# The last chunk's closing layers in halves of its tokens, and new slots for the side pieces

**Profiler page.** The page is one execution under the profiler, slowest core; times in us unless marked ns, Lnnn a source line. Parts: engine busy times, 40 slices in busy tenths (PEclk is TensorE's granted clock), DMA queues, the critical chain, the costliest instruction groups (busy, mean ns, idle before and its releaser), DMA issues.

```text
span 2201.9 us, 29349 instructions
## 1 busy us (share of the span) xinstructions
PE 1915.9 (87%) x9526; PEld 1336.4 (61%) x9526; DVE 2094.1 (95%) x2701; ACT 1557.9 (71%) x2407; POOL 1850.6 (84%) x1510
## 2 busy tenths in 40 slices
PE   7779798998989899897988979899897989989795
PEld 5346475765648566574765648566574756647564
DVE  4899999999999999999999999999999999999991
ACT  5666777768677776867778677776867767686641
POOL 4687898978989798997989889898898979898871
PEclk8899999999999999999999999999999999999898
DMA  4211212222122222212222222222212122221210
GB/s 155 61 60 44 86 52 62 72 68 87 55 76 64 67 73 65 90 53 66 64 69 82 61 75 70 60 71 69 84 56 71 58 77 73 63 82 51 74 45 10
DMA packets 103896, 149.86 MB, mean 68 GB/s; under 512 B 10936, under 2 KB 53568, under 8 KB 103616
## 3 DMA queue, kind: packets, MB, share of 16 engines
q1 hardware_dynamic: 103744, 147.99, 22.0%
HBM read 138.78 MB, written 9.18 MB: 67 GB/s over the span
## 4 chain that ended last, share of the span: by engine, by line
DVE 40%; PE 26%; issue 15%; POOL 12%; ACT 6%; DVEq 0%; DMA 0%; POOLq 0%; SPq 0%; ACTq 0%
DVE hrows L613 22%; DVE y L625 12%; POOL bu L987 8%; PE hT L374 5%; PE moe_ps L589 4%; PE side_ps L541 3%; PE side_ps L550 3%; DVE pre_ps L689 3%; PE side_ps L486 3%; PE pre_ps L460 2%; ACT dA_ps L793 1%; POOL hid L1154 1%; PE pre_ps L445 1%; PE pre_ps L437 1%; POOL xs L1082 1%
## 5 line engine op out<-in xcount | busy, mean ns | idle before, releaser
L987 POOL TENSOR_TENSOR bu<-xs,bbc 128x1024 f32<-128x1024 f32 x512 | 1222.9, 2394 | 137.1 <-DVE hrows L613 125.5
L793 ACT ACTIVATE dA_ps<-dt,alog_s 128x512 f32<-128x512 f32 x992 | 677.3, 688 | 474.2 <-DVE hrows L613 468.8
L374 PEld LDWEIGHTS hT<-ident,hrows 128*128 128x128 f32 x4096 | 496.7, 146 | 417.5 <-DVE y L625 157.9
L374 PE MATMUL hT<-ident,hrows 128*128 128x128 f32 x4096 | 619.0, 284 | 144.1 <-DVE y L625 142.1
L625 DVE SCALAR_TENSOR_TENSOR y<-hT,cT,y 128x512 f32<-128x512 f32 x960 | 699.0, 728 | 32.4 <-PE hT L374 30.0
L613 DVE TENSOR_TENSOR_SCAN hrows<-dA_ps,carry,bu 128x512 f32<-128x512 f32 x496 | 629.1, 1272 | 0.0
L613 DVE TENSOR_TENSOR_SCAN hrows<-dA_ps,bu 128x512 f32<-128x512 f32 x496 | 598.7, 1212 | 3.9 <-ACT dA_ps L793 3.4
L568 PE MATMUL moe_ps<-xnT,m1w 128*128 128x512 f32 x512 | 247.1, 605 | 30.0 <-ACT hid L959 30.0
L589 PE MATMUL moe_ps<-m2w,hid 128*128 128x256 f32 x1024 | 239.4, 379 | 0.0
L589 PEld LDWEIGHTS moe_ps<-m2w,hid 128*128 128x128 f32 x1024 | 190.8, 190 | 23.9
L1154 POOL TENSOR_TENSOR hid<-hid,grow 128x512 f32<-128x512 f32 x128 | 169.8, 1332 | 1.0 <-DMA grow<-g_rows 1.0
(11 more groups left out here) (192 smaller groups left out, 2436.6 us busy)
## 6 DMA issues: line engine op xcount, KB each, us to landing
bbc<-b_rows SPq DMA_DIRECT2D x256, 256.0 KB, 3.3
grow<-g_rows SPq DMA_DIRECT2D x128, 256.0 KB, 3.4
m1w<-in_m SPq DMA_DIRECT2D x128, 128.0 KB, 2.0
xn<-in_x SPq DMA_DIRECT2D x16, 512.0 KB, 5.0
xres<-in_x SPq DMA_DIRECT2D x16, 512.0 KB, 5.0
out_y<-hres SPq DMA_DIRECT2D x15, 512.0 KB, 3.2
win_s<-in_win SPq DMA_DIRECT2D x1, 1024.0 KB
f_s<-in_f SPq DMA_DIRECT2D x2, 512.0 KB, 5.3
```

Of the source, the lines that this page charges most:

```text
L374: t = pe.transpose(hT[i % NHT][:, g * P:(g + 1) * P], hrows[:, (q * G + g) % NH, j * P:(j + 1) * P], ident[:, :])
L793: act.activation(dA_tile(s), dt[c % 2][:, g, :], ACT.Exp, scale=nega[:, g, n:n + 1]).then_inc(s_dA, 1)
L987: pool.tensor_tensor(bu[i % NBU][:, :, :], xs[c % 2][:, 2 * half:2 * half + 2, :], bbc[q % NBB][:, :].unsqueeze(1).to_broadcast([P, 2, T]) ...
```

**Starting point.**

| quantity | value |
|---|---|
| median of 3 runs | 2204.45 us |
| profiled execution, its own time | 2203.69 us |
| its span in the trace | 2201.9 us |
| busy, PE / DVE / ACT / POOL | 1915.9 / 2094.1 / 1557.9 / 1850.6 us |
| PE and DVE busy in 2150 to 2170 us | 11.13 and 3.96 of 20 us |
| PE and DVE busy in 2170 to 2202 us | 18.63 and 5.40 of 32 us |
| DVE busy in 830 to 960 us | 128.22 of 130 us |

**Computes.**

```python
xn = _layernorm(x)                                   # x: (8, 1024, 256)
# Mamba: state of 16 for each of 512 channels, a scan over 1024 tokens
xs, z = split(xn @ in_proj.T); xs = silu(conv4(xs) + conv_b)
dt = softplus(xs @ x_proj[:16].T @ dt_proj.T + dt_b); Bm, Cm = ...
h_t = exp(dt * A) * h_{t-1} + dt * Bm * xs           # for each n of 16
y = sum_n(h_t * Cm) + D * xs
h = (y * silu(z)) @ out_proj.T
# the closing layers of a chunk ("post")
h = ln1(h + xn)
f = leaky_relu(h @ ffn_w1.T + b1) @ ffn_w2 + b2
attn = ln2(f + h)
# experts: top 2 of 8
moe = sum_e gate_e * (gelu(xn @ w1_e + b1_e) @ w2_e + b2_e)
out = x + attn + moe
```

**Patch.** The last chunk's closing layers are taken out of the per-chunk streams and written as `tail()` on each engine, in two halves of 256 tokens. The halves use eight banks among them: `half_bank` for the turned activations and the second feed-forward product, `layer_bank` for the first product, two column blocks to a bank. The `y` transposes and projections go half by half as well. The last norms run on two token tiles at a time, and the final multiply and add of both halves are on VectorE; each half is stored when it is done. Beside that, the slots of many side pieces move by one to three, in all chunks; the sum of the gates on VectorE moves from slot 10 to slot 18, while GpSimd's product with it stays at slot 16. The diff is cut to its core.

```diff
-        S_INP, S_DT, S_SOFT, S_SKIP = (5, 9, 16, 23), (35, 38, 39, 41), 44, (43, 46, 48, 50)
-        S_GT, S_GELU = (23, 25), 25
+        S_INP, S_DT, S_SOFT, S_SKIP = (5, 9, 16, 23), (33, 35, 38, 41), 44, (43, 46, 48, 50)
+        S_GT, S_GELU = (22, 25), 25
         S_OWN = tuple(S_GELU + LA + 1 + i for i in range(2))
-        S_YT, S_OUT, S_F1, S_F2 = (6, 7, 15, 17), (11, 9, 20, 22), (36, 37, 40, 42), (44, 46, 48, 51)
-        S_M1, S_GATE, S_M2 = (5, 7, 10, 12, 13, 15, 17, 18), (27, 31, 32, 37, 37, 40, 46, 51), (53, 52, 56, 58, 61, 63, 65, 66)
+        S_YT, S_OUT, S_F1, S_F2 = (6, 7, 16, 18), (13, 6, 19, 22), (35, 37, 39, 41), (43, 46, 48, 50)
+        S_M1, S_GATE, S_M2 = (5, 8, 10, 12, 13, 15, 17, 18), (27, 31, 32, 37, 37, 40, 45, 52), (53, 51, 56, 58, 61, 63, 65, 66)
...
+        LAST, BEHIND = NC - 1, TOTAL + STEPS
+
+        def half_bank(r):
+
+            return (pre_ps, dA[1])[r]
+
+        def layer_bank(r, i):
+
+            return ((dA[2], hT[0]), (hT[1], side_ps))[r][i]
...
+            def tail():
+                yield BEHIND
+                for r in range(2):
+                    w.wait_ge(s_ldone, r + 1)
+                    eng.dma_start(out_c[LAST][:, 2 * r:2 * r + 2, :], h1[:, 2 * r:2 * r + 2, :]).then_inc(s_out, 16)
...
                 if last:
-                    for j in range(J):
-                        yield at + S_YT[0]
-                        turn_y(j)
-                    for j in range(J):
-                        yield at + S_OUT[0]
-                        project(j)
+                    yield at + S_YT[0]
+                    for r in range(2):
+                        turn_y(2 * r)
+                        turn_y(2 * r + 1)
+                        project(2 * r)
+                        project(2 * r + 1)
...
+            def tail():
+                yield BEHIND
+
+                def turn_h1(r):
+                    w.wait_ge(s_ln, r + 1)
+                    for k in range(K):
+                        for j in range(2):
+                            t = pe.transpose(half_bank(r)[:, (2 * k + j) * P:(2 * k + j + 1) * P],
+                                             h1[:, 2 * r + j, k * P:(k + 1) * P], ident[:, :])
+                    t.then_inc(s_ltr, 1)
+
+                def first(r):
+                    w.wait_ge(s_lT, r + 1)
+                    for i in range(2):
+                        if r:
+                            w.wait_ge(s_lres, 1)
+                        for m in (2 * i, 2 * i + 1):
+                            for k in range(K):
+                                t = pe.matmul(layer_bank(r, i)[:, m % 2 * DM:(m % 2 + 1) * DM], f1_s[:, k, m * P:(m + 1) * P],
+                                              h1T[:, k, 2 * r * P:(2 * r + 2) * P], start=(k == 0), stop=(k == K - 1))
+                        t.then_inc(s_lf1, 1)
+
+                def second(r):
+                    w.wait_ge(s_lfT, 2 * r + 2)
+                    for j in (2 * r, 2 * r + 1):
+                        at = j % 2 * DM
+                        for m in range(F):
+                            pe.matmul(half_bank(r)[:, at:at + DM], fT[:, m, j * P:(j + 1) * P], f2_s[:, m, :],
+                                      start=(m == 0), stop=False)
+                        for k in range(K):
+                            t = pe.matmul(half_bank(r)[:, at + k * P:at + (k + 1) * P], h1T[:, k, j * P:(j + 1) * P],
+                                          ident[:, :], start=False, stop=(k == K - 1))
+                    t.then_inc(s_lf2, 1)
+
+                turn_h1(0)
+                first(0)
+                turn_h1(1)
+                second(0)
+                first(1)
+                second(1)
...
+            def tail():
+                yield BEHIND
+                xn_l, xres_l = xn[LAST % 3], xres[LAST % 2]
+
+                def half_stats(n):
+                    w.wait_ge(s_lres, n + 1)
+                    w.wait_ge(s_postrs, 8 * LAST)
+                    w.wait_ge(s_lrs, 4 * (n - 1))
+                    for j in (n % 2 * 2, n % 2 * 2 + 1):
+                        t = dve.bn_stats(post_st[:, j, :], h1[:, j, :])
+                    t.then_inc(s_lst, 1)
+                    w.wait_ge(s_lst, 2 * n + 1)
+                    for j in (n % 2 * 2, n % 2 * 2 + 1):
+                        t = dve.bn_aggr(post_mv[:, j, :], post_st[:, j, :])
+                    t.then_inc(s_lst, 1)
+
+                for r in range(2):
+                    w.wait_ge(s_omm, 2 * LAST + r + 1)
+                    w.wait_ge(s_out, 16 * LAST)
+                    w.wait_ge(s_xn, LAST + 1)
+                    dve.tensor_tensor(h1[:, 2 * r:2 * r + 2, :], post_bank(LAST, 2 * r)[:, :].rearrange("p (j d) -> p j d", j=2),
+                                      xn_l[:, 2 * r:2 * r + 2, :], ALU.add).then_inc(s_lres, 1)
+                    half_stats(r)
+                for r in range(2):
+                    w.wait_ge(s_lf2, r + 1)
+                    w.wait_ge(s_ltr, r + 1)
+                    w.wait_ge(s_ln, r + 1)
+                    dve.tensor_tensor(h1[:, 2 * r:2 * r + 2, :], half_bank(r)[:, :].rearrange("p (j d) -> p j d", j=2),
+                                      fb2_s[:, :].unsqueeze(1).to_broadcast([P, 2, DM]), ALU.add).then_inc(s_lres, 1)
+                    half_stats(2 + r)
+                    w.wait_ge(s_ln, r + 3)
+                    dve.tensor_tensor(h1[:, 2 * r:2 * r + 2, :], h1[:, 2 * r:2 * r + 2, :],
+                                      ln2_s[:, :].unsqueeze(1).to_broadcast([P, 2, DM]), ALU.mult).then_inc(s_laff, 1)
+                    w.wait_ge(s_laff, r + 1)
+                    w.wait_ge(s_fin, 2 * LAST + r + 1)
+                    dve.tensor_tensor(h1[:, 2 * r:2 * r + 2, :], h1[:, 2 * r:2 * r + 2, :],
+                                      xres_l[:, 2 * r:2 * r + 2, :], ALU.add).then_inc(s_ldone, 1)
...
-                yield at + 10
+                yield at + 18
                 w.wait_ge(s_gem, c + 1)
...
+            def tail():
+                yield BEHIND
+
+                def half_norm(n):
+                    w.wait_ge(s_lrs, 4 * (n + 1))
+                    for j in (n % 2 * 2, n % 2 * 2 + 1):
+                        t = act.activation(h1[:, j, :], h1[:, j, :], ACT.Identity,
+                                           bias=post_mr[:, j:j + 1], scale=post_rs[:, j:j + 1])
+                    t.then_inc(s_ln, 1)
+
+                def half_h1T(r):
+                    w.wait_ge(s_ltr, r + 1)
+                    w.wait_ge(s_f2mm, 2 * LAST)
+                    for k in range(K):
+                        t = act.activation(h1T[:, k, 2 * r * P:(2 * r + 2) * P], half_bank(r)[:, 2 * k * P:(2 * k + 2) * P],
+                                           ACT.Identity, bias=ln1_col[:, 1, k:k + 1], scale=ln1_col[:, 0, k:k + 1])
+                    t.then_inc(s_lT, 1)
+
+                def half_fT(r, i):
+                    w.wait_ge(s_lf1, 2 * r + i + 1)
+                    w.wait_ge(s_omm, 2 * NC)
+                    for m in (2 * i, 2 * i + 1):
+                        t = act.activation(fT[:, m, 2 * r * P:(2 * r + 2) * P], layer_bank(r, i)[:, m % 2 * DM:(m % 2 + 1) * DM],
+                                           ACT.Prelu, bias=fb1_s[:, m:m + 1], alpha=0.01)
+                    t.then_inc(s_lfT, 1)
+
+                half_norm(0)
+                half_h1T(0)
+                half_norm(1)
+                half_fT(0, 0)
+                half_fT(0, 1)
+                half_h1T(1)
+                half_fT(1, 0)
+                half_fT(1, 1)
+                half_norm(2)
+                half_norm(3)
...
+            def tail():
+                yield BEHIND
+                for n in range(4):
+                    h = slice(n % 2 * 2, n % 2 * 2 + 2)
+                    w.wait_ge(s_lst, 2 * (n + 1))
+                    w.wait_ge(s_hn, 2 * LAST)
+                    w.wait_ge(s_ln, n - 1)
+                    pool.tensor_scalar(post_ve[:, h], post_mv[:, h, 1], 1e-12, 1.0, ALU.add, ALU.mult).then_inc(s_lrs, 1)
+                    w.wait_ge(s_lrs, 4 * n + 1)
+                    pool.tensor_scalar(post_mr[:, h], post_mv[:, h, 0], -1.0, 1.0, ALU.mult, ALU.mult).then_inc(s_lrs, 1)
+                    pool.tensor_tensor(post_rs[:, h], post_ve[:, h], mhalf[:, 0:2], ALU.pow).then_inc(s_lrs, 1)
+                    w.wait_ge(s_lrs, 4 * n + 3)
+                    pool.tensor_tensor(post_mr[:, h], post_mr[:, h], post_rs[:, h], ALU.mult).then_inc(s_lrs, 1)
```

More of the change, by code:

```diff
@@ L172, in build_block @@
         (s_zmm, s_zt, s_szm, s_yz, s_ytr, s_yT, s_omm, s_hres, s_postst, s_postrs, s_hn, s_aff, s_h1tr, s_h1T, s_f1mm,
-         s_fT, s_f2mm, s_resid, s_last) = (sem(n) for n in (
+         s_fT, s_f2mm, s_resid) = (sem(n) for n in (
              "zmm", "zt", "szm", "yz", "ytr", "yT", "omm", "hres", "postst", "postrs", "hn", "aff", "h1tr", "h1T",
-             "f1mm", "fT", "f2mm", "resid", "last"))
+             "f1mm", "fT", "f2mm", "resid"))
```

(84 more changed lines are left out.)

10 lines of the change are left out of this document (5 added, 5 removed).

**Effect.** New time over old: 0.9918, so faster.

The changed kernel took 2185.3 us, the median of 4 runs (2184.03 to 2186.5), against 2204.22 us for the kernel before, run beside it: a ratio of 0.9918 with a 95% interval of 0.9901 to 0.9936. That is 18.9 us less; the prediction was 2191.5 us with a range of 2185 to 2198.

The account below looks back on a forecast made before the run. VectorE was taken to bound the kernel up to the last scan, then a serial chain over 512 tokens. End 12.4 us and slots 1 us gained, slips about 0.5 us back: 2191.5 us, range 2185 to 2198.

Parts of the forecast that it names:

- the end: Last chunk's closing layers, a serial chain over 512 tokens: halves gain 12.4 us, 8.7 until TensorE ends and 3.7 behind.
- the slots' term: Up to the last scan: new slots win back only part of VectorE's 17.2 us of waits, put at 1 us gained.
- slips: At the new hand-overs: slips take back about 0.5 us of the gain.
- the second projection ends no sooner: Last chunk: projections start about 1.9 us sooner, but the second still ends near 2160.6; transposes and copies come between.
- the first half's norm is hidden under the second half's projection: Last chunk: the first half's norm is hidden under the second projection; from there 20.1 us until TensorE ends at 2180.7.
- the clock stays up: TensorE in the closing layers: with shorter gaps the granted clock, 0.54 before in the first product, stays up.
- Behind the last product: After TensorE ends: half the tiles in statistics and norm, multiply and add on VectorE; 6.2 us instead of 9.9.
- halves add waits between the products: TensorE's feed-forward products by halves: waits of 1.1 and 0.5 us stand between them, within the 20.1 us sum.
- The feared loss: Scanning: later gate sum delays GpSimd's scan inputs, 1.2 us per chunk, 19 us lost, 2211 us; slower has chance 0.04.

**Why the prediction was right, and which term was too small.**

**Main cause.** The kernel became faster by 18.9 us (2204.22 to 2185.3 us) chiefly because the last chunk's closing layers now run in two halves, so that the first half's norm is done while TensorE projects the second half, and no idle time is left in which TensorE's clock falls. With the halves alone and all slots put back, the kernel took 2191.34 us against 2203.62 us, 12.3 us less. The new slots alone gave 2199.12 us, 4.5 us less.

The measured time lies at the lower edge of the stated range, 6.2 us under the forecast. In the traces the end gained 1.5 us more than forecast and the part ahead of it 5.2 us more; that the time still lies within is owed to the width of the range, not to the slots' term.

**The end: right in mechanism and size.** The prediction put its gain at 12.4 us (8.7 us until TensorE is done and 3.7 us behind that), less 0.5 us for slips. The traces show 13.4 us from the start of the last `y` multiply-add to the end of the span (52.3 to 38.9 us): 9.4 us until TensorE is done and 4.0 us behind. The slips allowed for did not show.

- That the second projection ends no sooner held: 10.7 us behind the start of the last `y` multiply-add before, 10.6 us after.
- That the first half's norm is hidden under the second half's projection held. From the last projection to the first product passed 9.2 us, now 1.5 us. When the first half's residual add was made to wait for both projections, with everything else left as changed, the end grew from 38.9 to 45.8 us: 4.5 us of waiting and 2.4 us by the clock, which then fell. This is the largest single part. Of the 9.4 us until TensorE is done it leaves some 2.5 us, which go with steps of half the size and were not measured apart.
- That the clock stays up held. Before, TensorE was idle from 2160.2 to 2166.6 us, the granted clock fell to its lower level (0.50 in 2168 to 2172 us, that is 1.2 of 2.4 GHz), and the first product took 10.2 us; after, the longest idle time between the projections and the last product is 1.1 us and the granted clock is 1.00 in every window from 2144 to 2172 us. Dummy products in the old order's gaps shortened its end by 3.7 us, so the clock alone is worth that much there. The Trainium skill says the same of the cause (TensorE: Matmul & The Clock Gate, "What's actually happening"): a gate passes all pulses or half of them, by how busy the array has lately been. This case's rows agree: the kernel before has 1.00 until 2164 us, 0.50 in 2168 to 2172 us and 1.00 again from 2176 us, with 0.68 and 0.54 in the windows of the changes.
- Behind the last product, 9.9 us until the last add became 5.9 us: half of it is the closing multiply and add, 3.4 us before, when GpSimd's half ended last (1.77 and 1.62 us), and 1.4 us after, with 0.69 us each on VectorE alone; the other half is statistics and norm over two token tiles instead of four (the norm 1.09 instead of 2.07 us). The prediction had 6.2 us.
- That halves add waits between the products held too: the prediction had 0.5 and 1.1 us, and the chain shows ScalarE's 0.85 us twice. From the first product's start to the last one's end passed 18.3 us, against 16.7 us in the old order with dummy products, both at full clock: 1.6 us given back. Against the 19.9 us of the kernel before, slowed by the clock, it is still a gain.

**The slots: right in direction, much too small.** This is the step that failed. The prediction took the waits of VectorE that the profile lists, 17.2 us over all chunks and at most 0.7 us at once, as the most that could be won, and put the gain at 1 us without working it out. By runs it is 4.5 us, and over 14 chunks of scanning 5.4 to 7.3 us (1833.0 to 1834.7 us with old slots, 1827.4 to 1827.6 us with new); up to 2.3 us of it was lost again in the last chunk, where the clock fell in some executions.

- What it missed most is that such waits stand in the same place of every chunk, and that one place can be put right at once. With the old slots VectorE's multiply-add waited 0.30 us in each even chunk and 0.18 us in each odd one, because TensorE's turning ahead of it stood behind a part of the first feed-forward product, which itself waited 1.03 us for ScalarE to free the one PSUM bank that it shares with the part put in the slot just before. These 14 waits cost 4.5 us, and with the new slots they are gone. Moving the dt and feed-forward pieces and the copy ahead of them, and nothing else, took these 14 chunks from 1833.0 to 1828.8 us. All the other moved slots alone did not shorten them (1834.7 us).
- The listed waits are also too short: a late multiply-add loses the 0.08 us by which it otherwise overlaps its scan. Measured from scan start to multiply-add start against the median, 74 late ones cost 25.1 us in these 14 chunks, where the listed waits sum to 17.0 us; the change left 47, which cost 19.4 us. This alone does not explain the miss, as the gain lies well under 17.2 us too.
- At one place of the even chunks, with TensorE at its lower clock, the wait grew from 0.37 us or less to mostly 1.36 us. With the halves and the old slots it was 1.25 to 1.27 us there, so the new slots are not shown to be the cause.

**The feared loss did not come.** The strongest way to a slower kernel was that the later gate sum holds up GpSimd's inputs for the scan, 1.2 us in each chunk. GpSimd was in fact held up: its product with the gate sum, which never waited before, waited 64.0 us over the 16 chunks, 4.0 us a chunk. But GpSimd had idle time to spend. Ahead of its inputs `bu` it stood idle 99.8 us before and 22.0 us after (250 to 2070 us; busy us, mean ns, then idle us and what ended it):

```profile
L987 POOL TENSOR_TENSOR bu<-xs,bbc 128x1024 f32<-128x1024 f32 x445 | 1063.3, 2395 | 99.8 <-DVE hrows L613 93.4 <-DMA bbc<-b_rows 4.9
L1111 POOL TENSOR_TENSOR bu<-xs,bbc 128x1024 f32<-128x1024 f32 x446 | 1064.2, 2393 | 22.0 <-DVE hrows L669 21.5
```

So the scan hardly felt it: the trace after has two waits of the scan for `bu` in 180 to 2100 us, 1.6 us in all, both in the last chunk, the longer of 1.2 us.

**What to carry to other kernels.**

Where a kernel ends in a serial chain over one block, cut the block in two and let one half's norm run under the other half's product: the gain is the hidden latency and, where TensorE would otherwise idle long enough for its clock to fall, the clock as well. A wait listed on the busiest engine can be less than it costs, as here: compare the start-to-start distance of a late instruction with that of an unhindered one, and count how often the same slot recurs. Price a change of a few microseconds in a stretch that repeats, between two fixed instructions in the trace, before trusting medians of executions that spread over 4 us.

**What the runs showed of the hardware that was not expected.**

With the same instructions ahead on TensorE and the same idle times between them, the granted clock fell to 0.66 in 2115 to 2120 us in the kernel with the new slots and the old closing layers, and stayed at 1.00 in the full change. The fall cost one wait of 1.67 us. From the scan of slot 30 of the last chunk to its last `y` multiply-add passed 75.5 us in the one and 73.7 us in the other; that is 1.8 of the 2.6 us by which the last multiply-add began later (2145.91 against 2143.36).

VectorE's add of 128x512 from two SBUF tiles took 1.63 us while GpSimd multiplied a tile of the same size, and 0.69 us alone in the changed kernel. GpSimd's multiply took 1.77 us there and 1.27 us in the scanning. The Trainium skill names the ground (GPSIMD Engine Reference, "1. Specifications"): the two engines share their SBUF interfaces, and one of the cases in which they collide is a VectorE instruction with two SBUF inputs. The rows of the kernel before agree:

```profile
2195.82 0.69 DVE L750 TENSOR_TENSOR hres<-hres,ln_s 128x512 f32<-128x512 f32 x1 [3.96 <-ACT hres L910]
2195.87 1.77 POOL L1108 TENSOR_TENSOR hres<-hres,ln_s 128x512 f32<-128x512 f32 x1 [2.19 <-ACT hres L910]
2196.55 1.63 DVE L754 TENSOR_TENSOR hres<-hres,xres 128x512 f32<-128x512 f32 x1
```

The first of these rows bounds it: VectorE's multiply, which also reads two SBUF tiles and began 0.05 us ahead of GpSimd's, took its 0.69 us all the same. The engine that came second was the one that took longer, first GpSimd's multiply and then VectorE's add.
